# Five-layer MoE and attention kernel: one indirect scatter or gather in flight at a time

## What was changed

Ahead of every scatter GpSimd now waits until all scatters sent so far have landed. Ahead of every gather of a group it waits until the gather before it in that group has landed, on the semaphore of that gather's slot. A scatter does not wait for gathers, nor a gather for scatters.

```diff
+        def scatters_landed(e, g, i):
+
+            after(e, s_sc, 16 * (2 * GT * g.i + i))
+
+        def gather_landed(e, g, i):
+
+            if i >= 0:
+                t, k = i // 2, i % 2
+                uses = g.i * (2 if t % GY < GT - GY else 1) + t // GY
+                e.wait_ge(s_g[t % GY], 16 * (2 * uses + k + 1))
+
         def pool_scatter(e, g, lo=0, hi=2 * GT, beat=None):
...
                 if beat and k == 0:
                     beat(e, t)
+                scatters_landed(e, g, i)
                 e.indirect_dma_start(xsc[:, :], at(posu[g.p], t, k), xnS[:, g.tile(t)], None).then_inc(s_sc, 16)
 
         def pool_gather(e, g, lo=0, hi=2 * GT, beat=None):
...
                 y = (t % GY * 2 + k) * D
+                gather_landed(e, g, i - 1)
                 e.indirect_dma_start(yg[:, y:y + D], None, ys[:, :], at(posg[g.p], g.order[t], k)).then_inc(s_g[t % GY], 16)
```

## What the kernel has to compute

```python
x = x + 0.5 * _L0_ffn_ref(ln(x))     # experts, top 2 of 8, swiglu
x = x + _L0_attn_ref(ln(x))          # 8 heads, keeps the top 25 scores of 256 in each row
x = x + 0.5 * _L0_ffn_ref(ln(x))     # the first experts again
x = x + 0.5 * _L1_ffn_ref(ln(x))     # experts, top 2 of 8, relu
x = x + _L1_attn_ref(ln(x))          # 16 heads over 256 fixed keys
x = x + 0.5 * _L1_ffn_ref(ln(x))     # the second experts again
```

```python
weights, sel = jax.lax.top_k(gate, k=2)          # two experts for each token
weights = softmax(weights)
y = expert(sel, x)                               # two layers of 128 -> 256 -> 128
out = (y of the two selected experts, weighted).sum()
```

## Baseline

| | |
|---|---|
| median of 3 runs | 1033.4 us (1031.38 to 1034.23) |
| the profiled execution | 1031.39 us, span 1029.6 us |
| mean granted TensorE clock | 0.824 |
| TensorE busy | 948.4 us (92%) |
| VectorE busy | 778.8 us (76%) |
| ScalarE busy | 576.0 us (56%) |
| GpSimd busy | 458.3 us (45%) |
| 96 gathers (L2228), mean of one | 95.3 us, 993 ns |
| 96 scatters (L2212), mean of one | 95.9 us, 999 ns |
| queue q0, the indirect transfers | 6144 packets, 12.60 MB, 4.1% of the 16 DMA engines |

### Profiler output for the unedited kernel

One profiled execution on the slowest core, in us unless ns is written; L12 is line 12 of the kernel. 1 busy time (PEld: TensorE's weight loads), 2 busy tenths in 40 slices (PEclk: granted clock), 3 DMA queues, 4 the chain that ended last, 5 costly groups with the idle time before them and its releaser, 6 DMA issues.

```text
span 1029.6 us, 18279 instructions
## 1 busy us (share of the span) xinstructions
PE 948.4 (92%) x5092; PEld 728.5 (71%) x5092; DVE 778.8 (76%) x3092; ACT 576.0 (56%) x1313; POOL 458.3 (45%) x538
## 2 busy tenths in 40 slices
PE   4989988999999898976999999999999999998993
PEld 2668866777777787765897677875666666667872
DVE  5865899999999999997455975446878787776243
ACT  3547754555555545533665544867766767763541
POOL 2630069987667857866002754003702050052044
PEclk9999965555555555555999999999999999999997
DMA  9976413000320000003675314630100000015852
GB/s 306 323 227 203 139 37 141 16 14 11 79 26 11 11 1 6 14 9 119 197 238 174 108 55 144 202 122 26 42 1 1 1 22 1 1 32 169 255 162 69
DMA packets 63460, 95.66 MB, mean 93 GB/s; under 512 B 12144, under 2 KB 41984, under 8 KB 63232
## 3 DMA queue, kind: packets, MB, share of 16 engines
q1 hardware_dynamic: 46272, 71.94, 23.5%
q0 software_dynamic: 6144, 12.60, 4.1%
q10 hardware_dynamic: 10944, 9.97, 2.9%
HBM read 69.94 MB, written 30.83 MB: 98 GB/s over the span
## 4 chain that ended last, share of the span: by engine, by line
PE 43%; DVE 4%; issue 2%; ACT 1%; DMA 1%; POOL 1%; SPq 1%; ACTq 0%; DVEq 0%; POOLq 0%
PE bank L806 10%; PE bank L409 6%; PE bank L791 5%; PE bank L422 5%; PE bank L366 4%; PE bank L378 4%; PE bank L781 3%; PE bank L775 3%; PE bank L397 1%; PE bank L323 1%; POOL yg L2228 1%; PE bank L767 1%; DMA yg<-ys,posg 1%; DMA xb<-xsc 0%; DVE x L1663 0%
## 5 line engine op out<-in xcount | busy, mean ns | idle before, releaser
L2228 POOL DMA_INDIRECT yg<-ys,posg x96 | 95.3, 993 | 142.0 <-issue 69.2
L1827 DVE MAX8 vb<-sg 128x8 f32<-128x256 f32 x384 | 143.0, 411 | 0.0
L1857 POOL TENSOR_SCALAR vb<-sS,vb 128x256 f32<-128x256 f32 x126 | 115.5, 929 | 51.4 <-DVE vb L1827 51.1
L2212 POOL DMA_INDIRECT xsc<-xnS,posu x96 | 95.9, 999 | 44.0 <-issue 21.7
L556 PEld LDWEIGHTS bank<-kn,qn 128*128 128x128 f32 x512 | 113.0, 323 | 1.5 <-ACT qn L1171 1.5
L409 PE MATMUL bank<-xbT,ws 128*128 128x256 f32 x456 | 113.0, 385 | 0.1
L556 PE MATMUL bank<-kn,qn 128*128 128x17 f32 x512 | 107.3, 351 | 1.0 <-ACT qn L1171 1.0
L1165 ACT ACTIVATE hb<-sS,negm 128x256 f32<-128x256 f32 x128 | 58.0, 503 | 83.6 <-POOL negm L2244 82.5
L1829 DVE MATCH_REPLACE8 sg<-vb,sg 128x256 f32<-128x256 f32 x256 | 102.5, 406 | 0.0
L1863 POOL TENSOR_TENSOR hb<-vb,hb 128x512 f32<-128x512 f32 x63 | 80.1, 1271 | 44.0 <-ACT hb L1165 33.2
L366 PE MATMUL bank<-xnT,ws 128*128 128x512 f32 x192 | 92.5, 611 | 0.8 <-ACT xnT L979 0.8
(11 more groups left out here) (225 smaller groups left out, 1919.0 us busy)
## 6 DMA issues: line engine op xcount, KB each, us to landing
ws<-tab_m SPq DMA_DIRECT2D x46, 450.0 KB, 3.8
ws<-tab_m SPq DMA_DIRECT2D x54, 321.0 KB, 3.4
xb<-xsc SPq DMA_DIRECT2D x76, 128.0 KB, 3.1
ys<-ysb ACTq DMA_DIRECT2D x76, 128.0 KB, 3.3
xsc<-qn SPq DMA_DIRECT2D x3, 2048.0 KB, 16.2
pk<-packed SPq DMA_DIRECT2D x1, 3209.0 KB, 10.8
tab_m<-packed SPq DMA_DIRECT2D x5, 512.0 KB
ws<-packed SPq DMA_DIRECT2D x8, 256.0 KB, 4.5
```

The source lines that it names most:

```text
L1827: e.max(m8s[:, m:m + 8], s).then_inc(A["tk"], 1)
L1857: i = e.tensor_scalar(msk[:, n * S:n * S + S], sS[:, s:s + S], m[:, n, TOPK - 1:TOPK], None, ALU.is_ge)
L2212: e.indirect_dma_start(xsc[:, :], at(posu[g.p], t, k), xnS[:, g.tile(t)], None).then_inc(s_sc, 16)
L2228: e.indirect_dma_start(yg[:, y:y + D], None, ys[:, :], at(posg[g.p], g.order[t], k)).then_inc(s_g[t % GY], 16)
```

## A guess before measuring

The prediction took the kernel, where the change acts, to be bound by GpSimd's series of 24 transfers at a layer's edge. Its terms of +40, +4, +50, +1, +11 and +36 us summed to +142 us: 1175 us, range 1148 to 1205 us.

## Timing with the edit

The kernel now needs 21.6% more time.

The changed kernel takes 1256.0 us (median of ten runs, 1250.3 to 1261.3) against 1032.8 us of the kernel before in the same comparison: the ratio is 1.216, 95% interval 1.214 to 1.219, 223 us slower. The forecast was 1175 us, 142 us slower, with a range up to 1205 us: the direction held, and the size missed the range.

The account below looks back on a forecast made before the run.

Parts of the forecast that it names:

- The wait for a landing puts the latency in place of the rate: GpSimd's series of 24 transfers: instead of every 1.25 us, each transfer waits for a landing 2.2 to 2.6 us after its start.
- The strongest counter-case: Lone transfers: landing signal about 1.2 us after start, the rest being queueing; wait costs nothing, 1033 us (within 0.3%: 0.01).
- The period: 2.45 us a scatter, 2.8 us a gather: Dense series: landing plus some 0.2 us to the next start, so each transfer costs 1.2 or 1.55 us more.
- First scatters +40 us: 24 scatters from 30.8 us, ahead of the block loads; DMA engines full until 45 us, first few some 5 us each.
- Sparse attention +4 us: Single transfers have time to land between selections; pairs and the last four scatters cost +4 us.
- The middle, 24 gathers and then 24 scatters, +50 us: Second sorted group's gathers from 558.3 us: +35 us, 5 us of it slack; then scatters 59 instead of 40 us.
- The gathers beside the second attention hidden, +1 us: Gathers beside the second attention are spaced and hidden, costing +1 us.
- S3's last sixteen scatters +11 us: The last sixteen scatters from 903.6 us, whose last landing the chain names, cost +11 us.
- the final gathers +36 us: The final 24 gathers from 990.3 us set the kernel's end: 23 x 1.55 us = +36 us.

## Afterwards

### Why the forecast had the direction right and the size wrong

The main cause of the slowdown: GpSimd's indirect transfers have a latency far above their rate. Sent one behind another they leave every 1.25 us; with a wait for each landing a scatter takes 2.99 us (2.23 us to the landing, 0.76 us from the landing to the next start) and a gather about 3.04 us on the mean (23 intervals in 70.0 us). Three series of 24, and then sixteen and again 24, stand where no other engine has work to hide them. That the blocking alone does it was shown by keeping a landing wait ahead of the transfers but pointing it at a landing seven or more transfers back: 1032.0 us, the time of the kernel before. The two halves of the change add: waiting scatters alone cost 120.5 us, waiting gathers alone 106.6 us, both 223 us.

Point by point:

- **The wait for a landing puts the latency in place of the rate.** Right. The strongest counter-case was that the 2.2 to 2.6 us were queueing behind other transfers and would shrink to 1.2 us for a lone one. A scatter alone lands after 2.23 us, and one among others, in the kernel that waits seven or more transfers back, after a median of 2.4 us, so the latency is the transfer's own. The Trainium skill, page "DMA: Bandwidth & Descriptors", section "Anatomy of one DMA — SWDGE (gpsimd) path", gives about 2.0 us plus the bytes at 436 GB/s for a transfer that GpSimd sends; for the 64 KB of one tile that makes an estimate of 2.15 us, and the trace's 2.23 us agrees. The same section of the Trainium skill calls HBM, the chip's DRAM, the heaviest target to get a write confirmed from; here the scatters, which write to DRAM, landed after 2.2 us and the gathers, which read DRAM and write to SBUF, after 2.4 to 2.6 us. Over the whole time to landing writes to DRAM are thus not the slower ones here; no run measures the confirmation by itself.
- **The period: 2.45 us a scatter, 2.8 us a gather.** This is the step that failed. The forecast put 0.2 us from a landing to the next start for every transfer, and none of its rows shows a transfer that waits for a landing. The second gather of a tile, with that wait alone, did start 0.26 us behind the landing. A scatter of the changed kernel waits for its row numbers and for the landing, the first gather of a tile for up to three things, and then the gap is 0.76 us. With the second wait taken off the scatters the gap fell to 0.27 us, the period to 2.49 us, and the kernel to 1221.3 us: this one term is 35 us. The same for 14 gathers brought 1248.8 us, 7 us less, as 14 x 0.5 us makes. In the run with the scatters each transfer that kept both waits kept its 0.76 us, beside neighbours that had dropped to 0.27 us.
- **First scatters +40 us.** 51.7 us. The mechanism was right, its sizes were not. The DMA engines were full until 45 us, as forecast, but two lone scatters took 6.97 and 6.61 us there and not 5 us, and between 52 and 64 us, with the first weights and constants on their way, two more took 5.81 and 5.79 us, which the forecast did not have. The first six intervals took 33.2 us, 15.3 us more than at 2.99 us each. The seventeen behind them took 2.99 us each instead of 2.45 us, 9 us more.
- **Sparse attention +4 us.** 9.4 us. VectorE's delay grew from 51.3 to 57 us in the first iterations, where two gathers follow each other in one iteration and one landed only after 7.4 us; with waiting gathers alone it was 7.9 us at the stage's end, so most of it is theirs.
- **The middle, 24 gathers and then 24 scatters, +50 us.** 75.4 us. Both series were on the path, as forecast. The gathers took 72.2 us from first to last start instead of 31.1 us, 41 us more and not 35 us. The slack behind them was 2 us and not 5 us: the first scatter follows the last gather's start by 2.9 us, before by 4.7 us. The scatters took 74.5 us instead of 38.2 us, 36 us more and not 19 us: their mean period was 3.24 us, the 2.99 us of a scatter with two waits and above it three landings of 3.0 to 3.5 us and a late start.
- **The gathers beside the second attention hidden, +1 us.** Wrong too, 25.2 us in three parts. First VectorE waited three times for a single gather, 8.2 us in all, and its delay grew from 136.1 to 144.3 us. Then GpSimd, which works in one order, reached the additions for the next chunk only behind its last gather, at 913 us; VectorE waited 8.9 us for them and TensorE for VectorE, and the delay grew to 154.2 us. With the additions and the rstd moved ahead of the last gathers the kernel took 1246.2 us, 9.8 us less. The last 7.5 us came from S3's first eight scatters, for which the forecast had no term: they hold the rstd of the attention's fourth chunk, which starts 160.3 us late where that of the chunk ahead of it was 154.2 us late. The halves of the change bear this out: with waiting gathers alone the delay grew ahead of these scatters (47.4 to 66.1 us) and not at them, with waiting scatters alone only at them (92.5 to 99.9 us), and with the second wait taken off the scatters the growth at them was 1.6 us.
- **S3's last sixteen scatters +11 us, the final gathers +36 us.** 20.5 and 40.9 us. The place was right in both; the period again makes most of the difference (15 x 0.54 = 8 us in the first, 23 x 0.24 = 6 us in the second).

Of the 81 us between the forecast and the result, the longer gap makes 42 us by the two runs that took waits off (35 and 7 us), and the second attention 24 us, of which some 6 us are in the 35 us as well. The other 20 us or so are the loaded DMA engines of the first scatters, the sparse attention, the smaller slack, and transfers that kept the longer gap or landed late.

TensorE's mean granted clock fell from 0.824 to 0.771, and its busy time rose by 26 us. No cost of that shows at the end. While TensorE waited for the first blocks, from 80 to 115 us, the granted clock was 0.50, the lower of its two levels (1.2 GHz), and still 0.51 from 115 to 125 us; yet the block loads were 51.7 us late, and VectorE's work on the blocks 51.4 us at 128 us and 51.3 us at 155 us, so no further time was lost behind the wait.

### What to carry to other kernels

For a series of small transfers ask for two numbers, the interval at which they leave and the time to landing; a wait for each landing trades the first for the second plus the wake-up (from landing to next start), here 1.25 us for 3 us. If a bound on what is in flight is wanted, wait for a landing several transfers back: seven or more back cost nothing here. Keep a wait that will block as the only one of its instruction, and look at what stands behind a hidden series in its engine's order before calling it hidden.

### What was not expected of the hardware

- The time from a landing to the start of GpSimd's next indirect transfer depends on how many waits that transfer has: 0.26 to 0.27 us with one, 0.74 to 0.79 us with two or three. The chain of the changed kernel shows a queue piece at the wait (POOLq L75) and 0.72 us of issue behind it:

```profile
541.83 2.29 DMA xsc<-xnS,posu
544.12 0.02 issue
544.14 0.02 POOLq L75
544.16 0.72 issue
544.88 2.23 DMA xsc<-xnS,posu
```

In the chain of the kernel whose scatters wait for the landing alone no such piece appears, only 0.27 us of issue. That the blocking wait then stands in an instruction of its own, ahead of the transfer, would explain both; what the 0.5 us are spent on was not tried. Waits that do not block cost nothing: with landing waits that pointed seven or more transfers back, none blocking, the transfers left every 1.25 us.
- A lone scatter of 64 KB landed 6.19 and 5.84 us after its start while plain fills kept the 16 DMA engines busy, against 2.23 us on quiet engines. The load made the landing late and not the sending: with waits that pointed nine or more transfers back, the first eight scatters left every 1.3 us into the same load and landed after 5.4 to 6.7 us.
